# Value projections, half of ff's output product, and the next rows' turns moved within the step of a fused attention, attention and expert kernel

## What was changed

Four things move; no arithmetic is added or taken away. (1) The V projection goes from the step's front into the loop, at tile 1 ahead of ff's products, with its copy ahead of the tanh of tile 1; the v2 projection goes from the front into tile 0, behind ff's products. The turn H goes behind the scores of tile 0. (2) Two of the four chunks of ff's output product go ahead of the last turns (T2a3, T2b3). (3) The next group's rows are normalised after the last head outputs are copied, not in tiles 1 and 2; their turns X and C go behind the last of `w_part`, ahead of G, and the split of X behind VectorE's last work of the step. (4) GpSimd takes the `rows` power ahead of the `next` one, and step 0 takes the next group's moments before its loop. The order of the banks follows.

```diff
@@ -58,16 +58,22 @@
     if attn1 and not attn2:
         uses += ["X0"]
     if attn1:
-        uses += ["K", "V"]
+        uses += ["K"]
     if attn2:
         uses += ["Y"]
     if attn1:
         uses += [f"Q{h}" for h in range(HP)]
     if attn2:
-        uses += ["H", "k2", "q2", "v2"]
+        uses += ["H", "k2", "q2"]
+        if not attn1:
+            uses += ["v2"]
     for p in range(TILES):
         if attn1:
+            if p == 1:
+                uses += ["V"]
             uses += [f"fg{p}", f"fh{p}"]
+            if attn2 and p == 0:
+                uses += ["v2"]
             if attn2 and p:
                 uses += [f"T2a{p - 1}", f"T2b{p - 1}"]
             if p:
@@ -78,16 +84,18 @@
             uses += [f"o2{p - 1}"]
         if attn1:
             uses += [f"T1a{p}", f"T1b{p}"]
-    if prepare:
-        uses += ["X", "C"]
     if attn1 and attn2:
         uses += [f"T2a{TILES - 1}", f"T2b{TILES - 1}"]
     if attn1:
         uses += [f"o1a{TILES - 1}", f"o1b{TILES - 1}"]
     if attn2:
-        uses += [f"o2{TILES - 1}", "P", "G"]
+        uses += [f"o2{TILES - 1}", "P"]
     elif attn1:
         uses += ["B"]
+    if prepare:
+        uses += ["X", "C"]
+    if attn2:
+        uses += ["G"]
     return uses
 
 
@@ -578,6 +586,9 @@
                     pool.wait_ge(attn2_consts, 2)
                     wait_read(pool, s, "k2")
                     spread(s, 0)
+                if s.attn1 and not s.attn2:
+                    pool.wait_ge(next_rows, 2)
+                    inverse_root("next", 2 * TILES, next_var_ready, 2, next_rstd_ready)
                 if s.attn1:
                     normalise(s, 0)
                 for p in range(TILES):
@@ -594,15 +605,15 @@
                         scatter(s, p)
                     if s.attn1 and p + 1 < TILES:
                         normalise(s, p + 1)
-                    if s.attn1 and not s.attn2 and p == 1:
-                        inverse_root("next", 2 * TILES, next_var_ready, 2, next_rstd_ready)
                 if s.attn1 and not s.attn2:
                     pool.wait_ge(weights_in, WEIGHTS_IN)
                     nc.gpsimd.tensor_copy(bv_wide[:], bv_s[:].to_broadcast([P, P])).then_inc(bv_ready, 1)
+                if s.attn2:
+                    inverse_root("rows", TILES, var_ready, 2 * s.g, rstd_ready)
                 if s.attn1 and s.g + 2 < groups:
+                    pool.wait_ge(next_rows, 2 * s.g + 4)
                     inverse_root("next", 2 * TILES, next_var_ready, s.g + 3, next_rstd_ready)
                 if s.attn2:
-                    inverse_root("rows", TILES, var_ready, 2 * s.g, rstd_ready)
                     wait_read(pool, s, "P")
                     wait(pool, scattered, 16 * TILES * (s.g - 1))
                     nc.gpsimd.tensor_tensor(rows_out[:, :, RT:RT + P], x1[:], z[:], ALU.add).then_inc(rest_sum, 1)
@@ -707,6 +718,10 @@
                                                 bias=bias_qk[:, half, 1:2])
                 free(s, "k2", last)
 
+            def keys1_in(s, name, to):
+                bank = take(s, name)[:].rearrange("p (b j) -> p b j", b=GB)
+                free(s, name, nc.scalar.copy(to[:], bank))
+
             def queries2_in(s):
                 bank = take(s, "q2")[:].rearrange("p (s t j) -> p s t j", s=2, t=TILES)
                 for half in range(2):
@@ -730,9 +745,7 @@
                 if s.attn1:
                     if not s.attn2:
                         free(s, "X0", affine(xnT, take(s, "X0"), LN_G, LN_B))
-                    for name, to in (("K", k1T), ("V", v1)):
-                        bank = take(s, name)[:].rearrange("p (b j) -> p b j", b=GB)
-                        free(s, name, nc.scalar.copy(to[:], bank))
+                    keys1_in(s, "K", k1T)
                 if s.route and not s.attn1:
                     route_in(s)
                 if s.attn1:
@@ -748,39 +761,41 @@
                     exp1(s, 0)
                 if s.attn2:
                     queries2_in(s)
+                if not s.attn1:
                     values2_in(s)
                 for p in range(TILES):
                     if s.attn1:
+                        if p == 1:
+                            keys1_in(s, "V", v1)
                         tanh(s, p)
                         if p + 1 < TILES:
                             exp1(s, p + 1)
+                    if s.attn1 and s.attn2 and p == 0:
+                        values2_in(s)
                     if s.attn1 and s.attn2 and p:
                         copy_out("2", turned2(s, p - 1), s, p - 1)
                     if s.attn1 and p:
                         out1(s, p - 1)
-                    if s.prepare and s.attn2 and p == 1:
-                        next_context(s.g + 1)
-                    if s.prepare and s.attn2 and p == 2:
-                        next_x(s.g + 1)
                     if s.attn2:
                         exp2(s, p)
                     if s.attn2 and not s.attn1 and p:
                         copy_out("2", turned2(s, p - 1), s, p - 1)
                     if s.attn1:
                         copy_out("1", pT1, s, p)
-                if s.attn1 and not s.attn2:
-                    next_context(1)
-                    next_x(1)
-                if s.prepare:
-                    free(s, "X", affine(xnT, take(s, "X"), LN_G, LN_B))
-                    free(s, "C", affine(cnT, take(s, "C"), CLN_G, CLN_B))
                 if s.attn2:
                     copy_out("2", turned2(s, TILES - 1), s, TILES - 1)
                 if s.attn1:
                     out1(s, TILES - 1)
+                if s.prepare:
+                    next_context(s.g + 1)
+                    next_x(s.g + 1)
+                if s.attn1:
                     act.wait_ge(y1_full, s.g + 1)
                     nc.scalar.copy(yT[:].rearrange("p (t b i) -> p b t i", t=TILES, b=PER_TILE),
                                    side_y.rearrange("p b (t i) -> p b t i", t=TILES)).then_inc(y1_read, 1)
+                if s.prepare:
+                    free(s, "X", affine(xnT, take(s, "X"), LN_G, LN_B))
+                    free(s, "C", affine(cnT, take(s, "C"), CLN_G, CLN_B))
                 if s.attn2:
                     free(s, "G", affine(h2T, take(s, "G"), LN2_G, LN2_B))
 
@@ -863,7 +878,6 @@
                 dve.wait_ge(next_shift_ready, g + 1)
 
             def next_moments(g):
-                wait(dve, next_rows, 2 * g)
                 moments("next", tiles_in(group_rows(x_s, g)) + tiles_in(group_rows(c_s, g)))
                 once("next", TILES, TILES)
                 twice("next", 0, 0).then_inc(next_var_ready, 1)
@@ -991,6 +1005,8 @@
                         nc.vector.tensor_copy(filling_at[:], next_at[:, 0]).then_inc(filling_at_ready, 1)
                 else:
                     split_x(s, "X0")
+                    dve.wait_ge(rows1_in, 32)
+                    next_moments(1)
                 if s.attn1:
                     scores1_in(s, 0)
                     sums1(s, 0)
@@ -1008,9 +1024,6 @@
                     if s.attn2 and not s.attn1 and p > 1:
                         out2(s, p - 2)
                     if s.attn1 and not s.attn2 and p == 1:
-                        dve.wait_ge(rows1_in, 32)
-                        next_moments(1)
-                    if s.attn1 and not s.attn2 and p == 2:
                         next_shift(1)
                 if s.attn1 and not s.attn2:
                     dve.wait_ge(weights_in, WEIGHTS_IN)
@@ -1022,8 +1035,6 @@
                     nc.vector.tensor_tensor(bias_q[:], bias_qk[:, :, 0:1].to_broadcast([P, 2, PER_TILE]),
                                             own_half[:, None, :].to_broadcast([P, 2, PER_TILE]),
                                             ALU.mult).then_inc(attn2_consts, 1)
-                if s.prepare:
-                    split_x(s, "X")
                 if s.attn1 and not s.attn2:
                     dve.wait_ge(rows_in, 32)
                 if s.attn1 and s.g + 2 < groups:
@@ -1047,6 +1058,8 @@
                     dve.wait_ge(bank_full[s.bank("B")], s.full("B"))
                     nc.vector.tensor_tensor(bo_s[:], bo_s[:], shared[s.bank("B")][:, 0:P], ALU.add).then_inc(
                         bank_free[s.bank("B")], 1)
+                if s.prepare:
+                    split_x(s, "X")
 
             for s in plan:
                 body(s)
@@ -1215,12 +1228,20 @@
                                 last = mm(bank[to:to + QW, half * GT // 2:(half + 1) * GT // 2],
                                           w[:, of:of + QW], rows[:, :, b, :])
                     done(s, name, last)
+
+            def project_values2(s):
                 bank = claim(s, "v2")
                 for b in range(GB):
                     for c in range(2):
                         last = mm(bank[c * SEQ:(c + 1) * SEQ, b * HP * D2:(b + 1) * HP * D2],
                                   hnT[:, b * SEQ:(b + 1) * SEQ], wv2_s[:, c].rearrange("p h d -> p (h d)"))
                 done(s, "v2", last)
+
```

(40 more changed lines are left out.)

## What the kernel has to compute

```python
def layer1(x, context):                    # x arrives layer-normed
    xn = layer_norm(x, ln_g, ln_b); cn = layer_norm(context, cln_g, cln_b)
    q = heads(xn @ Wq) * 64 ** -0.5
    k, v = split(cn @ Wkv)                 # one head, shared by all 16
    out = merge(softmax(q @ k.T) @ v) @ Wo
    h, gate = split(xn @ Wff1)             # 512 each
    return out + silu(gate) * h @ Wff2
def layer2(x):
    hn = _layernorm(x, ln1_g, ln1_b)
    q, k, v = (heads(hn @ w + b) for w, b in ((wq, bq), (wk, bk), (wv, bv)))
    x = x + merge(softmax(q @ k.T / sqrt(8)) @ v) @ wo + bo
    hn2 = _layernorm(x, ln2_g, ln2_b)
    idx = argmax(hn2 @ gate_w + gate_b)
    return x + (relu(hn2 @ w1[idx] + b1[idx]) @ w2[idx] + b2[idx])
x = x + layer1(_layernorm(x), ctx_1024)
x = x + layer2(_layernorm(x))
```

## Baseline

| | before |
|---|---|
| median of three runs | 670.19 us (668.94 to 670.55) |
| profiled execution, its own time | 668.5 us |
| its span in the trace | 666.4 us |
| TensorE matmul (PE) busy | 560.2 us, 84% |
| VectorE (DVE) busy | 435.7 us, 65% |
| ScalarE (ACT) busy | 389.8 us, 58% |
| GpSimd (POOL) busy | 312.1 us, 47% |

### Its profile

One profiled execution on the slowest core, in us unless ns is written; L12 is line 12 of the kernel. 1 busy time (PEld: TensorE's weight loads), 2 busy tenths in 40 slices (PEclk: granted clock), 3 DMA queues, 4 the chain that ended last, 5 costly groups with the idle time before them and its releaser, 6 DMA issues. The chain is left out here.

```text
span 666.4 us, 18565 instructions
## 1 busy us (share of the span) xinstructions
PE 560.2 (84%) x7401; PEld 435.7 (65%) x7401; DVE 435.7 (65%) x1104; ACT 389.8 (58%) x656; POOL 312.1 (47%) x312
## 2 busy tenths in 40 slices
PE   3877989998999899989988998999899664299994
PEld 1645756776667567756765776676567453199994
DVE  4482397569738964895588558845983374477773
ACT  3563588168727872695379447835762341278881
POOL 6161463256425741763266246604651531257774
PEclk9898999999999999999999999999999687599998
DMA  9650000000000000000000000310000391233330
GB/s 224 167 183 1 1 3 1 2 2 17 18 2 2 17 18 1 3 25 10 1 11 18 10 1 10 95 74 1 10 26 2 75 233 43 63 85 105 97 94 25
DMA packets 25547, 29.64 MB, mean 44 GB/s; under 512 B 5744, under 2 KB 21109, under 8 KB 25473
## 3 DMA queue, kind: packets, MB, share of 16 engines
q1 hardware_dynamic: 22688, 22.26, 12.7%
q0 software_dynamic: 2784, 6.32, 2.8%
HBM read 16.86 MB, written 12.16 MB: 44 GB/s over the span
## 5 line engine op out<-in xcount | busy, mean ns | idle before, releaser
L492 POOL TENSOR_TENSOR rstd_rows<-var_rows,minus_half 128x8 f32<-128x8 f32 (+1 forms) x16 | 21.3, 1332 | 150.4 <-DVE var_rows L840 78.0
L653 ACT COPY pT<-shared 128x512 f32<-128x512 f32 x128 | 68.0, 585 | 0.5 <-PE shared L1167 0.5
L1117 PE MATMUL score<-oT,wo_s 64*128 64x256 f32 x512 | 59.3, 382 | 3.0 <-ACT oT L659 3.0
L547 POOL TENSOR_TENSOR ffT<-ffT,tanh_g 128x512 f32<-128x512 f32 x32 | 40.9, 1278 | 41.3 <-DVE tanh_g L923 40.3
L1117 PEld LDWEIGHTS score<-oT,wo_s 64*128 64x128 f32 x512 | 50.1, 187 | 9.8 <-issue 3.4
L659 ACT COPY oT<-shared 128x512 f32<-128x512 f32 x64 | 34.3, 589 | 36.5 <-PE shared L1117 36.4
L873 DVE TENSOR_REDUCE max<-score 128x16 f32<-128x1024 f32 x32 | 39.1, 1221 | 21.5 <-PE score L1117 21.5
L878 DVE TENSOR_REDUCE max<-score 128x16 f32<-128x1024 f32 x32 | 38.2, 1192 | 16.5 <-PE score L1117 16.2
L915 DVE RECIPROCAL stage<-shared 128x128 f32<-128x128 f32 x32 | 29.7, 927 | 26.3 <-PE shared L1117 26.3
L540 POOL TENSOR_TENSOR prob_even<-prob_even,inv 128x1024 f32<-128x1024 f32 x16 | 30.4, 1900 | 33.1 <-DVE inv L886 33.1
L742 ACT COPY qT<-shared 128x512 f32<-128x512 f32 x64 | 37.5, 586 | 13.8 <-PE shared L1117 8.1
(11 more groups left out here) (190 smaller groups left out, 1529.4 us busy)
## 6 DMA issues: line engine op xcount, KB each, us to landing
sorted_in<-filling SPq DMA_DIRECT2D x8, 642.5 KB
qT<-sorted_in SPq DMA_DIRECT2D x39, 128.5 KB
expert_all<-in_experts SPq DMA_DIRECT2D x2, 2312.0 KB, 9.7
wo_s<-in_wo SPq DMA_DIRECT2D x2, 512.0 KB, 8.6
out_x<-qT,token_i POOLq DMA_INDIRECT x39
x_s<-in_x SPq DMA_DIRECT2D x2, 256.0 KB, 4.0
expert_all<-in_ctx SPq DMA_DIRECT2D x2, 256.0 KB, 4.3
stage<-in_wq SPq DMA_DIRECT2D x1, 512.0 KB, 3.5
```

Of the source, the lines that this page charges most:

```text
L492: nc.gpsimd.tensor_tensor(rstd[which][:, 0:n], var[which][:, 0:n], minus_half[:, 0:n], ALU.pow).then_inc(done, 1)
L547: nc.gpsimd.tensor_tensor(ffT[:, p, :], ffT[:, p, :], tanh_g[:], ALU.mult).then_inc(gated_ready, 1)
L653: free(s, name, nc.scalar.copy(to[:, half * HP // 2:(half + 1) * HP // 2, :], take(s, name)[:].rearrange("p (h t) -> p h t", h=HP // 2)))
L1117: return nc.tensor.matmul(to, lhsT, rhs, start=start, stop=stop)
```

## Measured

The edit saved 2.5% of the run time.

The kernel after takes 652.98 us (median of four runs, 651.77 to 653.62) against 669.83 us before (668.94 to 670.55): a ratio of 0.9751, 95% interval 0.9725 to 0.9776, so 16.9 us less. The two profiled executions lie 14.9 us apart (668.5 and 653.62 us), their spans 14.7 us (666.4 and 651.7); the difference between 16.9 and 14.9 is the spread of single runs. What follows accounts for the 14.7 us.

A forecast was written before the change was run, and what follows sets the result against it. The prediction took VectorE, almost unbroken from tile 0's sums, to pace TensorE in the tile loop. A front 0.9 us shorter in seven steps, loop and end net zero, gave 6.3 us: 670.2 becomes 664 us, range 655 to 671.

The forecast's parts named there:

- 0.9 us in each of seven steps with both attentions: Whole sum: each step with both attentions gets 0.9 us shorter, 6.3 us in all, taking 670.2 to 664 us.
- The forecast's first part: Step's front: without the first value projection (1.15 us), VectorE's sums of tile 0 start about 0.9 us sooner.
- Its second part: Loop and end of a step: the moves there were to change its length by net zero.
- V in the loop fills a wait: Loop, before ff's products of tile 1: the projection fills a 1.22 us wait for a copy, net about zero.
- H behind the first scores: Front: first scores come sooner by 0.60 more; k2 waits for H's copy, like 0.87 after G; sums gain 0.9, not 1.7.
- v2 and the freed ScalarE worth nothing: Loop: v2 stays ahead of attention two's first score, and normalisation taken off ScalarE frees an engine that VectorE hides.
- The end nets to zero: Step's end: X and C save about 1.4 us before the last turns, cost 1.2 plus some 0.3 at G.
- The way to slower: V's copy delays tile 1's tanh and end copies stall the gate product 1 us more: 674 us; chance of slower 0.16.

## Looking back

### Why the prediction was right in its direction and too small

It forecast 664 us, 655 to 671, and faster; the kernel after takes 653.0 us. The main cause of the gain is in two moves of the change: step 0's next rows, prepared early and turned late, and the first value projection (V) moved into the loop. Each was made alone in the kernel before: with step 0's moves alone it took 660.6 us against 668.8, with V's alone 661.4 against 668.2. In their traces the G turn of step 7 comes 5.74 us sooner with the first and 8.18 with the second, together 13.92 of the 14.34 us by which the whole change brings it forward.

**The step that failed: "0.9 us in each of seven steps with both attentions".** The sum left out step 0, which has no second attention. Nothing in it was sized, though the same lines of the change act there. Before, its loop was followed by eight normalising activations on ScalarE with TensorE idle beside them: TensorE waited 3.80 us for the rows, then ran ff's output product in 4.83 us at a lowered clock (0.65, then 0.50). Inside the loop a turn waited 2.83 us for VectorE, which had 2.5 us of the next rows' moments to do first. After, that product follows the loop at once and takes 3.62 us, and the activations run beside the head outputs' product. Step 0 fell from 55.91 to 49.79 us; with only its own changes made it fell to 50.30, a middle step staying at 64.2. With the late turns alone undone step 0 took 55.43 us, with the early moments alone undone 52.73. As step 0 varies by 1.1 us between kernels that leave it alone, the share of the turns is clear (from the loop's last turn to the next K product 21.66 us with them undone, 16.40 after) and that of the moments only roughly known.

**The term for the seven steps was right in kind, too small by about a fifth.** A middle step fell by 1.16 us, from 64.24 to 63.08, not 0.9; the seven steps together fell by 8.1 us, not 6.3. The forecast's first part, a shorter front that lets VectorE start its first sums 0.9 us sooner, was right: they start 0.95 us sooner in the step. V's move alone brings them and the step's end 1.23 us forward (63.00 us a step with it alone moved, 64.31 with it alone put back), and the moved H turn costs 0.30 of it. Its second part, that the loop and the end net to zero, came out 0.2 us better: from those sums to the next step's K product 49.81 us became 49.60. The last step with both attentions gained 1.82: V alone gives 1.23 there, the two chunks of ff's product ahead of the last turns 0.84 (with them put back it took 60.25 us against 59.41), and H costs 0.30. Before, that last turn waited 0.61 us, with no X and C ahead of it.

**V in the loop fills a wait: right.** The prediction had V cost nothing in the loop. The 1.22 us ahead of the turn of tile 0's second probabilities became 0.38.

**H behind the first scores: right, and a small loss.** The prediction had the scores gain more than the sums. The scores came 1.68 us sooner and the sums only 0.95, since ScalarE was busy with k2, which waited 0.87 us for the copy of H. With H put back, the step is 0.30 us shorter still.

**v2 and the freed ScalarE worth nothing: right.** With v2 back in the front a middle step took 63.07 us, with the normalising and the turns X and C back in their places 63.10, against 63.08.

**The end nets to zero: nearly right, but only with the halved product.** The prediction moved X and C at no net cost. The wait for the copy of the routing rows (G) grew from 0.87 to 1.33, 0.46 where 0.3 was forecast. Without the two chunks ahead of the last turns the step took 63.91 us: the exponent of the last tile is then waited for. The prediction did not see that hole nor price its cover.

**The way to slower did not come about.** It needed V's copy to delay the tanh of tile 1 and the queue of copies at the end to cost a further 1 us. In the trace of after VectorE's gate product of tile 1 starts with no wait for its tanh, with the copy of V ahead of it on ScalarE, and the wait at the end grew by 0.46.

### What to carry to other kernels

Price the first and last passes of a software pipeline on their own: they lack the other half's work to hide behind, and here one pass of nine held 6 of 15 us. When independent work is moved, put it where a copy is being waited for, and order what is left so that short turns stand between a producer and its copy's reader: G ahead of X and C turned a wait of 1.33 us into 0.18, for 0.92 us a step. Read the step's length from the trace: with the H turn put back it showed 0.3 us a step, where the whole time stayed at 653.0 us and single runs spread by 2 us.

### What the runs showed of the hardware

The clock of TensorE falls at the hole of step 0. Stretches of before (length, busy time of PE, PEld, DVE, ACT and POOL with their counts, granted clock of PE, DMA share, GB/s):

```profile
49.50:53.50 4.00, 0.21 (x2) 0.00 (x0) 0.49 (x1) 3.96 (x10) 0.71 (x2) 1.00 0.00 0
53.50:55.00 1.50, 1.49 (x9) 1.49 (x10) 0.00 (x0) 0.69 (x1) 0.00 (x0) 0.65 0.00 0
55.00:57.00 2.00, 2.00 (x6) 1.60 (x6) 1.85 (x7) 0.86 (x2) 0.00 (x0) 0.50 0.00 0
```

TensorE was busy for 0.21 of 4 us, the clock was still at 1.00 (2.4 GHz) and fell only when work was back, to 0.50 (1.2 GHz); in after it stays at 1.00 from 44 to 64 us. In the kernel after with only step 0's turns put back, the same hole has the clock fall within it already:

```profile
48.50:52.30 3.80, 0.03 (x1) 0.04 (x1) 0.26 (x1) 3.72 (x10) 0.47 (x2) 0.77 0.00 0
```

So when it falls differs between the two traces. The same product took 4.83 and 5.29 us behind the two holes against 3.62 without one: on it alone a hole cost 1.2 or 1.7 us beyond its own length. The Trainium skill's page "TensorE: Matmul & The Clock Gate", Part 1, says that a gate sets the clock by how busy the engine has been recently, with these two levels; the 1.00 and 0.50 of these traces agree.

GpSimd slows VectorE, depending on what it runs. VectorE's four operations that normalise `rows_out`, and GpSimd beside them, in before:

```profile
320.77 1.28 POOL L608 TENSOR_TENSOR rows_out<-x,z 128x512 f32<-128x512 f32 x1
320.83 2.06 DVE L853 TENSOR_SCALAR rows_out<-z,mv_rows,rstd_rows 128x128 f32<-128x128 f32 x4 [1.12 <-POOL rstd_rows L492]
```

and in after, where the `next` power comes between:

```profile
308.98 1.63 POOL L500 TENSOR_TENSOR rstd_next<-var_next,minus_half 128x8 f32<-128x8 f32 x1
310.58 1.28 POOL L619 TENSOR_TENSOR rows_out<-x,z 128x512 f32<-128x512 f32 x1
309.03 1.12 DVE L868 TENSOR_SCALAR rows_out<-z,mv_rows,rstd_rows 128x128 f32<-128x128 f32 x4 [1.17 <-POOL rstd_rows L500]
```

Beside the wide sum the four take 2.06 us, beside the small power 1.12, though the power lasts longer. The kernel as a whole is not the cause: in after's step 6, which has no `next` power, the four run beside the sum again:

```profile
436.07 2.08 DVE L868 TENSOR_SCALAR rows_out<-z,mv_rows,rstd_rows 128x128 f32<-128x128 f32 x4 [1.17 <-POOL rstd_rows L500]
```

Sum and power differ in operation and in size, and which of the two decides is not shown. The Trainium skill's page "SBUF — State Buffer", section "Who interferes with whom", names a port pair that the two engines share, as an exclusive lock, as the one source of contention; the 2.06 us beside the sum agree with it. By the section "Terms" of the Trainium skill's page "SBUF — State Buffer" that lock is held for the full instruction; the 1.12 us beside the 1.63 us of the power do not agree with that. Whether the 0.94 us pay here was not tried by itself: the G turn that reads those rows comes later anyway in after.
